# Two chunks of each of the first two images are pooled on GpSimd, and the opening's table is set anew

### What is the reference?

```
n    = group_norm(x, 32 groups)
v    = v_w n + v_b                              # 1x1 convolution
q, k = split(qk_w mean_2x2(n) + qk_b)           # on the pooled image, 12 heads of 32 channels
a    = softmax(temperature * l2norm(q) l2norm(k)^T)     # 32 x 32 per head, over positions
out  = x + proj_w (a v) + proj_b
```

### What does the change do?

GpSimd pools chunks 2 and 5 of image 0 and chunks 4 and 7 of image 1, with two additions and a scaling, in the output staging buffer, which nothing else uses before the first unit is evacuated. DVE skips these chunks. Users of a pooled chunk wait for the counter of the engine that makes it. The opening's table (`first`) is new; in the new tables a chunk of the next image is numbered 8 to 15. The steady table is the same apart from that numbering, and so is its copy `catch_up`.

```diff
+    ASIDE = {0: (2, 5), 1: (4, 7)}
...
-    first = Plan(slots=19, pools={0: 0, 2: 1, 6: 2, 7: 3, 9: 4, 10: 5, 11: 6, 13: 7}, shift=3,
-                  squares={2: 0, 5: 1, 7: 2, 8: 3, 9: 4, 10: 5, 13: 6, 15: 7},
-                  turns={5: 0, 7: 1, 8: 2, 9: 3, 11: 4, 12: 5, 15: 6, 16: 7},
-                  grams={7: 0, 8: 1, 9: 2, 10: 3, 13: 4, 15: 5, 17: 6, 18: 7},
-                  stats=8, group=0, split_gram=0, t={1: 0, 2: 1, 5: 2}, norms={1: 0, 4: 1, 5: 2},
-                  scores={3: 0, 6: 1, 7: 2}, logits=8, softmax=13, proj=14,
-                  value=16, splits={14: 0, 15: 1})
+    first = Plan(slots=19, pools={0: 8, 3: 9, 6: 10, 7: 11, 8: 12, 9: 13, 11: 14, 13: 15}, shift=3,
+                  squares={1: 8, 6: 9, 8: 10, 9: 11, 10: 12, 11: 13, 15: 14, 18: 15},
+                  turns={5: 8, 6: 9, 8: 10, 9: 11, 11: 12, 12: 13, 14: 14, 16: 15},
+                  grams={7: 8, 8: 9, 9: 10, 11: 11, 15: 12, 16: 13, 17: 14, 18: 15},
+                  stats={}, group=0, split_gram=0, t={1: 0, 2: 1, 6: 2}, norms={1: 0, 5: 1, 6: 2},
+                  scores={4: 0, 6: 1, 7: 2}, logits=9, softmax=11, proj=13,
+                  value=16, splits={13: 0, 14: 1})
...
+            def pool_aside(s, j):
+
+                n = aside_count(s, j)
+                halves = staged[:, 0:2, :].rearrange("p n w -> p (n w)")[:, 0:NT * CH // POOL]
+                pool.wait_ge(x_loaded[slot(s, j)], 16 * (s.half + 1))
+                if s.b == 1:
+                    pool.wait_ge(s_scaled, 1)
+                wait_count(pool, aside_summed, n - 1)
+                rows = xs[:, slot(s, j), :].rearrange("p (r a w) -> p r a w", a=POOL, w=W)
+                nc.gpsimd.tensor_tensor(halves.rearrange("p (r w) -> p r w", w=W), rows[:, :, 0, :], rows[:, :, 1, :],
+                                        ALU.add).then_inc(aside_paired, 1)
+                pool.wait_ge(aside_paired, n)
+                couples = halves.rearrange("p (n w) -> p n w", w=POOL)
+
+                previous = [NCH * b + c for b, chunks in ASIDE.items() for c in chunks if NCH * b + c < NCH * s.b + j]
+                if previous:
+                    pool.wait_ge(turned, max(previous) + 1)
+                    pool.wait_ge(chunk_summed, max(previous) + 1)
+                nc.gpsimd.tensor_tensor(pooled_rows(s, j), couples[:, :, 0], couples[:, :, 1], ALU.add)\
+                    .then_inc(aside_summed, 1)
+                pool.wait_ge(aside_summed, n)
+                pool.wait_ge(shift_ready, s.b + 1)
+                nc.gpsimd.tensor_scalar(pooled_rows(s, j), pooled_rows(s, j), 1.0 / (POOL * POOL),
+                                        neg_shift[:, s.parity:s.parity + 1], ALU.mult, ALU.add)\
+                    .then_inc(aside_centred, 1)
+
+            def intake_of(s):
+
+                ahead = {max(n - 2, p + 1): n for p, n in zip((-1, *ASIDE.get(s.b, ())), ASIDE.get(s.b, ()))}
+                for j in range(NCH):
+                    if j in ahead:
+                        pool_aside(s, ahead[j])
+                    channel_sums_of(s, j)
...
-            for j in range(NCH):
-                channel_sums_of(fixed(0), j)
+            intake_of(fixed(0))
...
@@ evacuate
+                    if s.b == 0:
+                        act.wait_ge(chunk_summed, max(NCH * b + c for b in ASIDE for c in ASIDE[b]) + 1)
...
@@ take_pool
+                if is_aside(s, j):
+                    return
                 dst = pooled[:, j % 2, :]
```

More of the change, by code:

```diff
@@ L53, in __init__, with turned @@
             self.proj, self.value, self.splits = proj, value, splits
[L55 to L63, removed]
+        def turned(self, u):
+            return sum(v <= u for v in self.turns)
@@ L64, in conv_attention_program @@
+    steady = Plan(slots=UNITS, pools={0: 8, 3: 9, 6: 10, 9: 11, 10: 12, 14: 13, 17: 14, 20: 15}, shift=3,
+                  squares={4: 8, 7: 9, 9: 10, 14: 11, 15: 12, 19: 13, 20: 14, 22: 15},
+                  turns={5: 8, 7: 9, 9: 10, 12: 11, 14: 12, 17: 13, 20: 14, 22: 15},
+                  grams={8: 8, 9: 9, 12: 10, 15: 11, 16: 12, 20: 13, 22: 14, 23: 15},
+                  stats={23: 2}, group=1, split_gram=3, t={6: 0, 9: 1, 10: 2}, norms={7: 0, 10: 1, 11: 2},
                   scores={10: 0, 11: 1, 12: 2}, logits=15, softmax=17, proj=19,
@@ L65, in conv_attention_program @@
                   value=21, splits={})
-    first = Plan(slots=19, pools={0: 0, 2: 1, 6: 2, 7: 3, 9: 4, 10: 5, 11: 6, 13: 7}, shift=3,
-                  squares={2: 0, 5: 1, 7: 2, 8: 3, 9: 4, 10: 5, 13: 6, 15: 7},
-                  turns={5: 0, 7: 1, 8: 2, 9: 3, 11: 4, 12: 5, 15: 6, 16: 7},
-                  grams={7: 0, 8: 1, 9: 2, 10: 3, 13: 4, 15: 5, 17: 6, 18: 7},
-                  stats=8, group=0, split_gram=0, t={1: 0, 2: 1, 5: 2}, norms={1: 0, 4: 1, 5: 2},
-                  scores={3: 0, 6: 1, 7: 2}, logits=8, softmax=13, proj=14,
-                  value=16, splits={14: 0, 15: 1})
+    catch_up = Plan(slots=UNITS, pools={0: 8, 3: 9, 6: 10, 9: 11, 10: 12, 14: 13, 17: 14, 20: 15}, shift=3,
+                  squares={4: 8, 7: 9, 9: 10, 14: 11, 15: 12, 19: 13, 20: 14, 22: 15},
+                  turns={5: 8, 7: 9, 9: 10, 12: 11, 14: 12, 17: 13, 20: 14, 22: 15},
+                  grams={8: 8, 9: 9, 12: 10, 15: 11, 16: 12, 20: 13, 22: 14, 23: 15},
+                  stats={23: 2}, group=1, split_gram=3, t={6: 0, 9: 1, 10: 2}, norms={7: 0, 10: 1, 11: 2},
+                  scores={10: 0, 11: 1, 12: 2}, logits=15, softmax=17, proj=19,
+                  value=21, splits={})
@@ L194, in conv_attention_program @@
         centred = sem("centred")
+        aside_paired = sem("aside_paired")
+        aside_summed = sem("aside_summed")
+        aside_centred = sem("aside_centred")
         squares_taken = sem("squares_taken")
@@ L251, in following, with plan_of, taken, taken_early @@
             return Step(s.b + n, (s.parity + n) % 2, s.half + (s.parity + n) // 2)
[L253 to L259, removed]
+        def plan_of(s):
+            return catch_up if s.b == 0 else steady
+        def taken(s, n):
+            return following(s, 1 + n // NCH), n % NCH
+        def taken_early(n):
+            return fixed(n // NCH), n % NCH
+        def present(s, n):
+            return s.b + 1 + n // NCH < B
+        def is_aside(s, j):
+            return j in ASIDE.get(s.b, ())
+        def aside_count(s, j):
+            return sum(b < s.b or (b == s.b and c <= j) for b, chunks in ASIDE.items() for c in chunks)
+        def own_count(s, j):
+            return NCH * s.b + j + 1 - aside_count(s, j)
+        def pooled_rows(s, j):
+            return staged[:, 2, 0:0 + NT * PCH] if is_aside(s, j) else pooled[:, j % 2, :]
+        def wait_centred(eng, s, j):
+            if is_aside(s, j):
+                eng.wait_ge(aside_centred, aside_count(s, j))
+            else:
+                eng.wait_ge(centred, own_count(s, j))
         def slot(s, j):
@@ L375, in channel_sums_of @@
+            def intake_of(s):
[4 more added lines that the diff above has]
+                    channel_sums_of(s, j)
             def channel_sums_of(s, j):
-                pool.wait_ge(centred, NCH * s.b + j + 1)
+                wait_centred(pool, s, j)
                 if j == 0:
                     wait_count(pool, channel_summed, s.b)
-                    nc.gpsimd.tensor_copy(pooled_sum[:, :], pooled[:, j % 2, :]).then_inc(chunk_summed, 1)
+                    nc.gpsimd.tensor_copy(pooled_sum[:, :], pooled_rows(s, j)).then_inc(chunk_summed, 1)
@@ L381, in channel_sums_of @@
                 else:
                     pool.wait_ge(chunk_summed, NCH * s.b + j)
-                    nc.gpsimd.tensor_tensor(pooled_sum[:, :], pooled_sum[:, :], pooled[:, j % 2, :], ALU.add)\
+                    nc.gpsimd.tensor_tensor(pooled_sum[:, :], pooled_sum[:, :], pooled_rows(s, j), ALU.add)\
                         .then_inc(chunk_summed, 1)
@@ L405, in _ @@
             for b in range(1, B):
-                for j in range(NCH):
-                    channel_sums_of(fixed(b), j)
+                intake_of(fixed(b))
         @block.tensor
@@ L442, in shift, with turn @@
                     .then_inc(shift_done, 1)
-            def turn(s, j, u, n):
-                pe.wait_ge(centred, NCH * s.b + j + 1)
+            def turn(s, j, u, n, plan):
+                wait_centred(pe, s, j)
                 bank = turn_bank(s, j)
                 if bank is bank_f:
-                    at = {blk: v for v, blk in steady.scores.items()}
+                    at = {blk: v for v, blk in plan.scores.items()}
                     reads = ((-1, m_scaled, NT * n), (at[0], s_read, NT * n + 1), (at[1], s_read, NT * n + 2),
-                             (steady.logits, rows_read, n + 1), (steady.proj, p1_lo_ready, NT * n + 1),
-                             (steady.value, m_scaled, NT * (n + 1)))
-                    previous = max((v for v in steady.turns if v < u), default=-1)
```

(63 more changed lines are left out.)

### Where does the old version spend its time?

How to read it: one execution, slowest core, us unless ns; L and a number is a source line. 1 busy time by engine, 2 the same in 40 slices (tenths; PEclk the granted TensorE clock), 3 DMA queues, 4 the chain that set the end, 5 groups by cost and what they waited for, 6 DMA issues and landing times.

```text
span 1350.3 us, 20538 instructions
## 1 busy us (share of the span) xinstructions
PE 1313.5 (97%) x7275; PEld 1136.8 (84%) x7275; DVE 1052.3 (78%) x2258; ACT 872.2 (65%) x1385; POOL 235.5 (17%) x152
## 2 busy tenths in 40 slices
PE   5689999999999999999999999999999999999999
PEld 4668888888888888888888888888888888888887
DVE  7987878787987878888787988778888787985632
ACT  6556766757667566765757667566765757666454
POOL 3311212112111112212112211112212112210000
PEclk9879999999999999999999999999999999999999
DMA  9324554544545445553544545444553544542223
GB/s 341 93 81 141 162 169 139 157 163 148 172 155 152 150 148 161 164 169 136 160 163 146 175 154 161 133 154 161 165 169 135 159 164 146 174 154 92 77 103 126
DMA packets 109717, 205.03 MB, mean 152 GB/s; under 512 B 10032, under 2 KB 11184, under 8 KB 109616
## 3 DMA queue, kind: packets, MB, share of 16 engines
q1 hardware_dynamic: 109616, 203.73, 46.8%
HBM read 103.03 MB, written 100.66 MB: 151 GB/s over the span
## 4 chain that ended last, share of the span: by engine, by line
PE 87%; DVE 7%; issue 3%; ACT 2%; DMA 0%; ACTq 0%; DVEq 0%
PE main L414 18%; PE main L416 17%; PE main L415 17%; DVE pooled L894 3%; PE bank_f L543 3%; PE bank_f L467 3%; PE bank_c L414 2%; PE gram_a L481 2%; PE bank_c L416 2%; PE bank_c L415 2%; PE bank_d L414 2%; PE bank_d L416 2%; PE bank_d L415 2%; ACT x_hi L683 2%; PE bank_d L543 1%
## 5 line engine op out<-in xcount | busy, mean ns | idle before, releaser
L692 ACT ACTIVATE staged<-main,small 128x512 f32<-128x512 f32 x384 | 262.8, 688 | 366.9 <-PE main L416 349.7
L414 PE MATMUL main<-x_hi,m_hi 128*128 128x512 f32 x1152 | 470.4, 408 | 0.7 <-DVE m_lo L1078 0.7
L416 PE MATMUL main<-x_hi,m_lo 128*128 128x512 f32 x1152 | 451.0, 392 | 0.0
L415 PE MATMUL main<-x_lo,m_hi 128*128 128x512 f32 x1152 | 450.3, 391 | 0.0
L880 DVE SCALAR_TENSOR_TENSOR x_lo<-xs,small,x_hi 128x1536 fp32r<-128x1536 f32 x128 | 238.4, 1863 | 136.3 <-ACT x_hi L683 136.3
L383 POOL TENSOR_TENSOR pooled_sum<-pooled_sum,pooled 128x384 f32<-128x384 f32 x112 | 194.8, 1739 | 716.8 <-DVE pooled L910 716.7
L416 PEld LDWEIGHTS main<-x_hi,m_lo 128*128 128x128 f32 x1152 | 216.3, 188 | 47.8
L414 PEld LDWEIGHTS main<-x_hi,m_hi 128*128 128x128 f32 x1152 | 217.1, 188 | 39.5 <-DVE m_lo L1078 0.9
L415 PEld LDWEIGHTS main<-x_lo,m_hi 128*128 128x128 f32 x1152 | 217.4, 189 | 38.3
L894 DVE TENSOR_REDUCE pooled<-xs 128x384 f32<-128x1536 f32 x128 | 223.2, 1744 | 26.4 <-DMA xs<-x 26.4
L704 ACT ACTIVATE squares<-xs,small 128x1536 bf16<-128x1536 f32 x128 | 201.1, 1571 | 0.1
(11 more groups left out here) (205 smaller groups left out, 2094.9 us busy)
## 6 DMA issues: line engine op xcount, KB each, us to landing
xs<-x SPq DMA_DIRECT2D x128, 768.0 KB, 5.5
y<-staged SPq DMA_DIRECT2D x384, 256.0 KB, 3.4
xs<-L_conv_qk_w SPq DMA_DIRECT2D x1, 1152.0 KB, 14.1
xs<-L_conv_v_w SPq DMA_DIRECT2D x1, 576.0 KB, 14.4
xs<-L_conv_proj_w SPq DMA_DIRECT2D x1, 576.0 KB, 10.9
small<-L_conv_temperature SPq DMA_DIRECT2D x4, 0.4 KB, 9.1
small<-L_conv_qk_b SPq DMA_DIRECT2D x2, 1.5 KB, 7.2
small<-L_conv_v_b SPq DMA_DIRECT2D x1, 1.5 KB, 5.3
```

What stands on the lines that cost most here:

```text
L414: nc.tensor.matmul(dst, lhs[0], rhs[0], start=start, stop=False, skip_group_check=skip)
L415: nc.tensor.matmul(dst, lhs[0], rhs[1], start=False, stop=False, skip_group_check=skip)
L416: return nc.tensor.matmul(dst, lhs[1], rhs[0], start=False, stop=stop, skip_group_check=skip)
L692: nc.scalar.activation(staged[:, u % STAGES, :], main_bank[u % 3][:, :], ACT.Identity, bias=bias[:, NT * s.parity + o:NT * s.parity + o + ...
```

### How long did it take before?

| what | value |
|---|---|
| time, median of 3 | 1351.99 us (1351.62 to 1352.62) |
| the profiled execution's own time | 1352.34 us |
| its span | 1350.3 us |
| mean granted clock | 0.991 |
| PE busy | 1313.5 us, 97% |
| DVE busy | 1052.3 us, 78% |
| ACT busy | 872.2 us, 65% |
| GpSimd busy | 235.5 us, 17% |
| first chunk pooled by DVE from | 5.99 us |
| statistics of image 0 written at | 30.80 us |
| first output matmul (unit 0) from | 92.30 us |
| PE's granted clock, 60 to 70, 70 to 80, 80 to 90 us | 0.97, 0.50, 0.85 |

### What was predicted before the run?

After the opening PE was taken as the bound, so the gain was an earlier first output matmul: 0.9 + 2.0 - 0.8 = 2.1 us off 1352.0, rounded up a little to 1349.6 us, range 1346.5 to 1352.6.

### Did it help?

The edit hardly moved the run time (+0.31%).

The changed kernel takes 1356.99 us (median of 9 runs, 1355.66 to 1359.14) against 1352.65 us before (9 runs, 1351.62 to 1353.85): a ratio of 1.0031, 95% interval 1.0021 to 1.0041, slower by 4.3 us. The profiled execution took 1359.14 us (span 1357.1), so it is 2.2 us above the median, the longest of the nine.

A forecast was written before the change was run, and what follows sets the result against it.

The forecast's parts named there:

- After the opening PE is the bound and nothing changes there.: Stretch after the opening: PE busy almost without a gap, table unchanged; the gain is how much before 92.30 us output starts.
- A chunk aside costs about 3.5 us.: GpSimd's pooling of one chunk: 2.0 + 1.0 + 0.5 = 3.5 us, from its times for additions and copies.
- the feared way to the other side: A chunk aside costs 5 us or more from strided reads, sums hold DVE 2 us in image 0, logits' delay stays: 1353 us.
- Image 0: the statistics come 0.9 us earlier.: Image 0 on DVE: two chunks leave it (4.3 us), last chunk done about 0.7 us earlier, statistics 0.9 us earlier.
- The logits begin 2.7 us later, because the gram product of chunk 2 and the turn of chunk 3 come first.: Image 0's chain on PE: the gram waits for DVE's reduce of chunk 3, so logits begin about 2.7 us after 64.45 us.
- The second copy of t comes later, at small cost.: Image 0's chain: the later second copy of t shares a loss of about 0.8 us with GpSimd's slowing of DVE.
- From the logits to the reciprocal 7.7 us become 2.6.: DVE from the logits' end to the reciprocal: three reduces in 7.7 us become one reduce and one low half, 2.6 us.
- GpSimd slows DVE, by a part of 0.8 us.: GpSimd's pooling slows DVE's operations; about 0.8 us lost together with the later second copy of t.
- One more low half ahead of the projection, 0.5 us, and nothing behind it.: Image 0's chain after the reciprocal: one more low half precedes the projection, costing 0.5 us.
- The low clock of PE may last shorter.: PE at half speed at 70 to 80 us may stay so for less time; reason to round the gain up a little.

### Why was the prediction wrong?

The forecast was 1349.6 us, within 1346.5 to 1352.6: a sum of 2.1 us off 1352.0, rounded up to 2.4. Measured were 1356.99 us against 1352.65, outside the range and on the other side. The main cause: image 0's chain of dependent steps, which alone sets the end of the opening, got longer although DVE got less to do. In the profiled executions the first output matmul moved from 92.30 to 99.28 us. The change took work off DVE and put two new things on the chain: GpSimd's additions beside DVE's logits, and waits of PE for intake work set ahead of the scores. Each half is slower by itself, the new table by 3.4 us (1355.98) and the pooling on GpSimd by 2.5 us (1355.08), and the two together by 4.3 us. The largest single part that was shown by an edit is GpSimd's pooling of chunk 7 beside the logits: with that chunk held back until the logits were written, and nothing else changed, the kernel took 1354.04 us, 2.9 us less.

Three terms of the sum failed: image 0's 0.9 us of gain was a loss of 1.5 us, the 2.7 us that the logits wait longer were 4.7 us, and the 0.8 us set aside for GpSimd's slowing of DVE and for the later copy of t together were 2.4 us in the logits alone. Step by step:

- *After the opening PE is the bound and nothing changes there.* Right: 1257.8 us from the first output matmul to the end, 1258.0 before.
- *A chunk aside costs about 3.5 us.* Right in size: 1.8 + 0.83 + 0.59 = 3.2 us. The strided second addition was no slower than a plain one, so the feared way to the other side did not come about by that route; its other part, that the sums hold DVE back in image 0, did.
- *Image 0: the statistics come 0.9 us earlier.* Wrong in sign: 1.5 us later in the profiled execution (32.25 against 30.80 us). The step that failed is the walk through the queue. Chunk 2 lands at 11.58 us, and GpSimd, waiting for it, has the sums of chunks 0 and 1 behind it, so DVE's next reduce waited 3.03 us; and the centring beside GpSimd's addition took 1.20 us in place of 0.42. With image 0's chunks back on DVE the kernel took 1354.83 us, 2.2 us less than the changed kernel.
- *The logits begin 2.7 us later, because the gram product of chunk 2 and the turn of chunk 3 come first.* Right in mechanism, short in size: the wait from the scaled scores to the logits grew from 3.05 to 7.73 us, by 4.7. The 2.7 us are what PE waited for the low half that the gram product needs; the gram product and the turn themselves, 2.2 us more, were left out. The logits began at 73.11 against 64.45 us, 8.7 us later, as they also had 1.5 us from image 0 and 2.5 us between there and the scaled scores.
- *The second copy of t comes later, at small cost.* Not settled in size. The stretch to the scaled scores grew by 2.5 us in the profiled execution. PE stood 1.53 us ahead of the turn of chunk 1, now set before the third t block, and the granted clock then fell to 0.50 from 52 to 55 us, where the 18 products between that turn and the t block took 3.72 us. But in the kernel with chunk 7 held back, which has the same order up to there, PE stood 1.38 us, the clock stayed at 1.00, the same products took 2.23 us and the stretch 24.94; and with the scores turned first, again the same order up to there, it was 23.48 us against 23.45 before the change. With the old order put back there in the new table alone, the stretch fell by 1.7 us and the time by 0.85 us, which is not clear of the noise. So the low clock of the profiled execution is a large part of the 2.5 us, and how much the order costs in a typical execution stays open.
- *From the logits to the reciprocal 7.7 us become 2.6.* Right: counted from the start of the logits' last operation, 8.21 us became 3.05, 5.2 us less where 5.1 were forecast. But gain and loss are not separate terms. With the scores turned ahead of the gram product, the changed kernel won 4.6 us in the wait for the logits and lost 4.6 us at the exponentials, and took 1356.08 us: the wait for the intake was only moved from one place on the chain to the next. Adding the terms hid that.
- *GpSimd slows DVE, by a part of 0.8 us.* Wrong in size. In the logits alone it was 2.4 us, since their four additions have all operands in SBUF and fell on GpSimd's three operations: 3.6 us in place of 1.25. DVE's reduces kept their 1.75 us beside GpSimd (the one at 65.85 us ran beside a GpSimd addition), and so did the low halves, which read PSUM (0.55 us). The Trainium skill, "SBUF — State Buffer", section "SBUF: two separate sides", says that DVE and GpSimd share a pair of ports which one instruction holds for its whole length against the other, and that on DVE's side this concerns instructions in a two-port mode, and those with two SBUF inputs when GpSimd's reads SBUF. The trace agrees for the additions, which were held up, and for the reduces and low halves, which were not. The centring has one SBUF input and was held up as well, by 0.04 to 0.8 us (0.42 us alone, 0.46 beside the end of a GpSimd addition, 1.20 at the most); by that rule it would be in a two-port mode, which the trace does not show. The amounts go by the rows: 0.8 us for that centring, 2.0 us for three additions and 0.35 us for the fourth.
- *One more low half ahead of the projection, 0.5 us, and nothing behind it.* The stretch from the reciprocal to the projection grew by 0.25 us; what follows it was left out: PE now has two gram products in place of one, beside two turns, between projection and value product, and the value product begins 0.9 us later after the first operation on the projection than before. In the new table alone this was 2.1 us, as DVE also pools chunk 7 there.
- *The low clock of PE may last shorter.* No: it only moved. The mean granted clock from 60 to 90 us was 0.77 in both kernels, and at 80 to 90 us, where the projection now falls, it was 0.53.

What stays open: the parts above are from one profiled execution each and sum to 7.0 us, the medians differ by 4.3, and what spreads the executions of the changed kernel from 1355.66 to 1359.14 was not settled. With chunk 7 held back the five shorter executions had a mean granted clock of 0.994 and the five longer ones 0.990 to 0.992, but with the scores turned first two at 0.994 took 1356.38 and 1357.18 us, so the clock does not order them all. The two halves and the single edits do not add up either, as waits move. A table that has the scores turned early and the exponentials free as well was not tried.

### What carries over to other kernels?

A chain of short dependent operations is not made faster by relieving the busiest engine beside it: ask for each operation on the chain what its engine's order puts ahead of it, and follow the wait after it is removed, as it may only move to the next step. Work that is given to GpSimd is best kept away in time from those of DVE's operations on the chain that have two operands in SBUF, and from its scalings (the centring); beside DVE's reduces it cost nothing here. Holding one such piece back by one wait gave 2.9 us. And an engine that does sums for others as well as the new work must not wait for a late transfer with the sums queued behind it: that held DVE for 3.03 us here.

### What did the runs show of the hardware?

- An addition of 128 x 768 on GpSimd with rows 64 words long took 1.81 us, one of 128 x 384 with both operands at a stride of two words 0.83 us, where a plain addition of 384, of two different tensors, took 1.00 us: the stride cost nothing.
- Three DVE additions of 128 x 128 took 0.69 us with GpSimd idle and 2.71 us beside its additions; a DVE reduce of 1536 elements took 1.75 us either way.
- Five executions had the same order on PE around 50 us. In three, PE stood idle for 1.51, 1.53 and 1.71 us ahead of one turn, and the granted clock then fell to 0.50 for about three us; in two it stood for 0.91 and 1.38 us, and the clock stayed at 1.00. At 0.50 (the lower of the levels 1.2 and 2.4 GHz) 18 matmuls of 128 x 256 took 3.72 us, at 1.00 they took 2.23.
